# One block from attention to the last stage: the first write's weights prepared in attention's second slot, its sums inverted in attention's tail

### Which function is being tuned?

```python
def attention(qkv_in, qkv_w, pos):          # 16 heads of 32, two batches: 32 heads in the kernel
    ...
    scores = einsum('bqhd,bkhd->bhqk', q, k) / sqrt(HD)
    scores = where(mask, scores, -1e+30)
    p = softmax(scores, axis=-1)
    o = einsum('bhqk,bkhd->bqhd', p, v)
    return o.reshape(b, l, H)

def rat_write(res, y, wod_w, wab_w, wab_b, du_w, du_b):
    o_d = y @ wod_w.T
    A_B = y @ wab_w.T + wab_b
    ...
    return (hs * A_full + out * B_full).reshape(b, l, H * C)

x = x + layer(layernorm(x))                 # read, attention, rat_write, read, MLP, rat_write
x = x + ffn(layernorm(x))
```

### Which lines change?

Attention becomes a set of functions that run in one block with the write, the MLP and the rest. The clearing of semaphores moves from behind attention to ahead of it, and a second clearing is done by GpSimd during the MLP. All tiles get fixed places in one memory map. The preparation of the write's weights is called at fixed slots of attention, the sums are inverted in two halves of 16 heads, and the first two tiles' loads are issued in attention's last slots.

```diff
+def build_rest(nc, io, k, zone):
+    att = build_attention(nc, io, k, zone)
+    w1 = build_write1(nc, io, k, zone, att)
     ...
+        def _(sp):
+            def early(slot):
+                if slot == 1:
+                    w1["prepare_sync"](sp)
+            att["sync"](sp, early, lambda i: w1["sync_ahead"](sp, i))
+            w1["sync"](sp, lambda i: mlp["sync_ahead"](sp, i))
     ...
+        def _(act):
+            def early(slot):
+                if slot == 1:
+                    w1["prepare_scalar"](act)
+                if slot == 2:
+                    w1["prepared"](act)
+            att["scalar"](act, early)
     ...
+        def _(pool):
+            att["gpsimd"](pool)
+            w1["gpsimd"](pool, lambda i: mlp["gpsimd_ahead"](pool, i))
+            pool.wait_ge(mlp["mm_u"], KS)
+            for handle in renewed:
+                pool.sem_clear(handle)
     ...
+        def _(dve):
+            def early(slot):
+                if slot == 0:
+                    w1["constants"](dve)
+                if slot == 1:
+                    w1["prepare_vector"](dve)
+            att["vector"](dve, early, lambda i: w1["vector_ahead"](dve, i))
+            w1["vector"](dve)
```

Each engine's attention body calls `early(s.off)` first in its slot. The functions called:

```diff
+        def prepare_sync(sp):
+            for i in range(parts):
+                sp.dma_start(wraw[:, part], io["wo1"][:, part]).then_inc(w_in[i], 16)
+            sp.dma_start(rw[:], io["wr2"]).then_inc(rw_in, 16)
+            ...
+        def prepare_vector(dve):
+            dve.wait_ge(rw_in, 16)
+            dve.wait_ge(prep, 2)
+            dve.tensor_tensor(spf[:, HD:]..., ALU.mult).then_inc(prep, 1)
+            for i in range(parts):
+                dve.wait_ge(w_hi, i + 1)
+                dve.tensor_tensor(wl[:, part], wraw[:, part], wh[:, part], ALU.subtract).then_inc(w_lo, 1)
+            dve.wait_ge(small_in, 64)
+            dve.tensor_copy(brow[:], braw[:]).then_inc(prep, 1)
+            ...
+        def load_sums(sp, b):
+            att["stored"](sp, (b + 1) * HEADS // B)
+            sp.dma_start(sums[:, b], half_of("oS", b)).then_inc(sums_in, 16)
+        def sync_ahead(sp, i):
+            if i == 0:
+                load_sums(sp, 0)
+            if i == 1:
+                store_inverse(sp, 0)
+            if i == 2:
+                att["values_read"](sp)
+                load_outputs(sp, Step(None, 0, TILES), 0)
+                load_inverse(sp, 0)
+                att["tables_read"](sp)
+                load_state(sp, Step(None, 1, TILES), 0)
+                load_outputs(sp, Step(None, 1, TILES), 1)
         def sync(sp, after):
             def body(s, p, live):
+                if s.reg is None and s.off == 2:
+                    load_sums(sp, 1)
+                if s.reg is None and s.off == 3:
+                    store_inverse(sp, 1)
+                if s.reg is None and s.off == 4:
+                    load_inverse(sp, 1)
     ...
-            steps(sp, TILES, LAST + 1, 2, body, LAST + 2, after=after)
+            steps(sp, TILES, LAST + 1, 2, body, LAST + 2, start=2, after=after)
     ...
+            att["scores_out"](pe)
+            pe.wait_ge(w_lo, parts)
+            pe.wait_ge(ready, 7)
+            pe.wait_ge(rr_in, 16)
     ...
-            build_attention(nc, io, k)
         retire(nc, k["settled"])
-        build_middle(nc, io, k)
+        build_rest(nc, io, k, zone)
```

More of the change, by code:

```diff
@@ L989, in build_write1, with sync, body @@
-def build_write1(nc, io, k, zone):
+        def sync(sp, early, after):
+            def body(s, p, live):
+                if s.reg is None:
+                    early(s.off)
+                if live(0):
+                    if (s - 4).exists():
+                        sp.wait_ge(x_mm, count(s - 4, PK, PK))
+                    sp.sem_inc(k["settled"], 1)
+                    at = ds(s.at(HD), HD)
+                    for dst, parts in ((qa, ((0, 0), (0, 0), (0, 1))), (ka, ((1, 0), (1, 1), (1, 0)))):
+                        for j, (side, hl) in enumerate(parts):
+                            sp.dma_start(dst[j * HD:(j + 1) * HD, p, :].bitcast(F32),
+                                         io["qkT"][side, hl, at, :]).then_inc(in_[p], 16)
+                if live(2):
+                    sp.wait_ge(mt_lo, count(s - 2, 1, 1))
+                    sp.sem_inc(k["settled"], 1)
+                    slot = (s.off - 2) % RING
+                    for hl in range(2):
+                        sp.dma_start(qa[K3 + hl:K3 + hl + 1, slot, :].bitcast(F32).rearrange("o (q j) -> o q j", j=P),
+                                     mt[hl][:]).then_inc(m_in, 16)
+                if live(5):
+                    sp.wait_ge(o_ok, count(s - 5, 2, 2))
+                    sp.sem_inc(k["settled"], 1)
+                    r, at = (p + 1) % 2, ds((s - 5).at(HD), HD)
+                    for half in range(2):
+                        sp.dma_start(io["oT"][half, at, :], ot[half * HD:(half + 1) * HD, r, :])\
+                          .then_inc(o_out[r], 16)
+                    sp.dma_start(io["oS"][ds((s - 5).at(), 1), :], ot[2 * HD:VW, r, :]).then_inc(o_out[r], 16)
+            steps(sp, HEADS, LAST + 1, RING, body, LAST + 2, after=after)
@@ new lines, in stored, with tensor, scores, turn_max @@
+        def stored(sp, heads):
+            for r in range(2):
+                sp.wait_ge(o_out[r], 16 * 3 * heads // 2)
+        def tensor(pe):
+            def scores(s, p, g):
+                if g == 0:
+                    pe.wait_ge(in_[p], dma_count(s, RING, 6))
+                if due(s, QT, reduced[g - 1] if g else 0):
+                    pe.wait_ge(mx_ok, count(s, QT, reduced[g - 1] if g else 0))
+                masks = []
+                for qi, off in rows[g]:
+                    at, kk = off, 0
+                    while kk < (qi + 1) * P:
+                        n = min((qi + 1) * P - kk, 512 - at % 512)
+                        last = kk + n == (qi + 1) * P
+                        pe.matmul(psS[:, at:at + n], qa[0:K3, p, qi * P:(qi + 1) * P], ka[0:K3, p, kk:kk + n],
+                                  start=True, stop=not last)
+                        at, kk = at + n, kk + n
+                    if (qi, off) != rows[g][-1] and at % 512:
+                        mm = pe.matmul(psS[:, at - P:at], k["ident_b"][:], k["mask_b"][:], start=False, stop=True)
+                    else:
+                        masks.append(psS[:, at - P:at])
+                for out in masks:
+                    mm = pe.matmul(out, k["ident_b"][:], k["mask_b"][:], start=False, stop=True)
+                mm.then_inc(s_mm, 1)
+            def turn_max(s, slot):
+                pe.wait_ge(mx_ok, count(s - 1, QT, QT))
+                pe.transpose(psX[slot % 2][0:QT, 512:512 + P], mx[:, (slot - 1) % 2], k["ident"][:]).then_inc(mt_mm, 1)
+            def scoresT(s, slot, j):
+                if j == 0:
+                    pe.wait_ge(m_in, dma_count(s - 2, 1, 2))
+                if j == 2:
+                    pe.wait_ge(pl4_ok, count(s - 2, 1, 1))
+                    pe.wait_ge(mt_lo, count(s - 1, 1, 1))
+                elif due(s - 2, 2 * PK, 2 * (j - 1)):
+                    pe.wait_ge(exp_ok, count(s - 2, 2 * PK, 2 * (j - 1)))
+                out = psX[(slot + j) % 2]
+                for ki in packs[j]:
+                    at, q = base[ki] - base[packs[j][0]], ki * P
+                    while q < L:
+                        n = min(L - q, 512 - at % 512)
+                        pe.matmul(out[:, at:at + n], ka[0:KM_, slot, ki * P:(ki + 1) * P], qa[0:KM_, slot, q:q + n],
+                                  start=True, stop=q > ki * P)
+                        at, q = at + n, q + n
+                for ki in packs[j]:
+                    at = base[ki] - base[packs[j][0]]
+                    mm = pe.matmul(out[:, at:at + P], k["ident_b"][:], k["maskT_b"][:], start=False, stop=True)
+                mm.then_inc(x_mm, 1)
+            def values(s, r, g):
+                if g == 0:
+                    pe.wait_ge(vl_ok, count(s - 3, 1, 1))
+                if g == 3:
+                    pe.wait_ge(pl4_ok, count(s - 3, 1, 1))
+                for half, ki in blocks[g]:
+                    if half == 0:
+                        pe.wait_ge(pl_ok, count(s - 3, PK - 1, ki + 1))
+                    if ki == 0 and (s - 4).exists():
+                        pe.wait_ge(o_ok, count(s - 4, 2, half + 1))
+                    q0 = max(ki * P, half * 512)
+                    n = half * 512 + 512 - q0
+                    at = base[ki] + q0 - ki * P
+                    for part in (ph, pl):
+                        mm = pe.matmul(psO[0:VW, half, 512 - n:512], vs[:, r, ki, :], part[:, r, at:at + n],
+                                       start=(ki == 0 and part is ph), stop=(ki == (3, 7)[half] and part is pl))
+                    if ki == (3, 7)[half]:
+                        mm.then_inc(av_mm, 1)
+            pe.wait_ge(ones_ok, 2)
+            def body(s, slot, live):
+                for i in range(SG):
```

(205 more changed lines are left out.)

401 lines of the change are left out of this document (72 added, 329 removed).

### What did one profiled run look like?

The page is one execution under the profiler, slowest core; times in us unless marked ns, Lnnn a source line. Parts: engine busy times, 40 slices in busy tenths (PEclk is TensorE's granted clock), DMA queues, the critical chain, the costliest instruction groups (busy, mean ns, idle before and its releaser), DMA issues.

```text
span 2375.8 us, 34032 instructions
## 1 busy us (share of the span) xinstructions
PE 2200.8 (93%) x11560; PEld 1803.2 (76%) x11560; DVE 1333.3 (56%) x1744; ACT 1066.8 (45%) x1594; POOL 987.4 (42%) x613
## 2 busy tenths in 40 slices
PE   6999859999984999799999999998799999999999
PEld 5777736666653888688788899997678888888887
DVE  7778736777754888433333357677465265265322
ACT  3444426888883777621222346666322132122111
POOL 0111116999994778300000177873254153154110
PEclk9999967999997999899999999999899999999999
DMA  4777732333324666354553568778565465465443
GB/s 178 233 245 235 225 111 77 95 103 97 102 56 156 221 218 235 131 173 148 159 181 110 190 229 301 294 291 302 201 194 193 157 202 186 151 195 186 147 146 98
DMA packets 208614, 424.61 MB, mean 179 GB/s; under 512 B 16434, under 2 KB 131890, under 8 KB 181636
## 3 DMA queue, kind: packets, MB, share of 16 engines
q1 hardware_dynamic: 208516, 423.31, 54.2%
HBM read 284.31 MB, written 138.67 MB: 178 GB/s over the span
## 4 chain that ended last, share of the span: by engine, by line
PE 49%; DMA 8%; DVE 5%; ACT 3%; issue 2%; POOL 1%; SPq 1%; DVEq 0%; ACTq 0%
PE s_m_psG L2167 7%; PE s_m_psU L2167 7%; PE s_psF L2541 6%; PE s_psF L2543 6%; PE s_psF L2542 6%; PE s_w_psA L1751 5%; PE s_w_psB L1751 5%; DMA s_f_q<-wq 4%; DMA y<-s_f_xb 2%; PE s_w_psR L1268 1%; POOL s_f_q L2454 1%; PE s_w_psT L1783 1%; DVE s_w_ab L1529 1%; PE s_w_psB L1220 1%; DMA s_f_xl<-xnT 1%
## 5 line engine op out<-in xcount | busy, mean ns | idle before, releaser
L2541 PE MATMUL s_psF<-s_f_wh,s_f_xh 128*128 128x512 f32 x1024 | 402.3, 393 | 11.4 <-DVE s_f_xl L2420 6.6
L2543 PE MATMUL s_psF<-s_f_wh,s_f_xl 128*128 128x512 f32 x1024 | 400.2, 391 | 0.0
L985 POOL TENSOR_TENSOR s_a_pl<-s_a_pf,s_a_ph 128x1024 fp32r<-128x1024 f32 x128 | 302.0, 2391 | 22.6 <-ACT s_a_pf L950 22.5
L2416 ACT ACTIVATE s_f_xh<-s_f_xl 128x2048 fp32r<-128x2048 f32 x64 | 122.7, 1917 | 390.1 <-PE s_psF L2543 318.5
L895 DVE TENSOR_REDUCE s_a_mx<-s_psS 128x1 f32<-128x512 f32 (+7 forms) x256 | 185.1, 754 | 119.9 <-PE s_psS L825 119.5
L2514 POOL TENSOR_TENSOR s_f_xb<-s_f_xb,s_f_fb 128x512 f32<-128x512 f32 x64 | 98.8, 1543 | 358.5 <-DMA s_f_xb<-x 340.4
L2541 PEld LDWEIGHTS s_psF<-s_f_wh,s_f_xh 128*128 128x128 f32 x1024 | 193.6, 189 | 55.0 <-DVE s_f_xl L2420 9.5
L1919 POOL TENSOR_TENSOR s_w_yl<-s_w_y,s_w_yh 128x1024 fp32r<-128x1024 f32 x32 | 76.1, 2401 | 371.9 <-ACT s_w_yh L1831 371.9
L2543 PEld LDWEIGHTS s_psF<-s_f_wh,s_f_xl 128*128 128x128 f32 x1024 | 193.4, 189 | 40.9
L2420 DVE TENSOR_TENSOR s_f_xl<-s_f_xl,s_f_xh 128x2048 fp32r<-128x2048 f32 x64 | 161.2, 2519 | 80.9 <-ACT s_f_xh L2416 80.9
L2542 PE MATMUL s_psF<-s_f_wl,s_f_xh 128*128 128x512 f32 x512 | 201.2, 393 | 0.0
(11 more groups left out here) (310 smaller groups left out, 5674.3 us busy)
## 6 DMA issues: line engine op xcount, KB each, us to landing
s_f_xl<-xnT SPq DMA_DIRECT2D x64, 1024.0 KB, 5.7
s_q_xt<-xT SPq DMA_DIRECT2D x16, 1024.0 KB, 7.5
s_q_xc<-xP SPq DMA_DIRECT2D x16, 1024.0 KB, 9.5
hsD<-s_q_hs SPq DMA_DIRECT2D x16, 1024.0 KB, 4.8
s_w_hin<-hsD SPq DMA_DIRECT2D x16, 1024.0 KB, 4.9
hs<-s_w_res SPq DMA_DIRECT2D x16, 1024.0 KB, 3.9
s_m_raw<-giT SPq DMA_DIRECT2D x32, 512.0 KB, 4.4
mlpT<-s_m_mo SPq DMA_DIRECT2D x64, 256.0 KB, 2.4
```

The source lines that it names most:

```text
L985: pool.tensor_tensor(pl[:, r, cols], pf[:, j - 1], ph[:, r, cols], ALU.subtract).then_inc(pl_ok, 1)
L2541: pe.matmul(out[:], xh[:, u % 2, kt], high(c, kt), start=(kt == 0), stop=False)
L2543: mm = pe.matmul(out[:], xl[u % 3][:, kt], high(c, kt), start=False, stop=(kt == KD - 1))
```

### What were the times without the change?

| what | before |
|---|---|
| median of 3 runs | 2377.79 us (2370.19 to 2379.58) |
| profiled execution, its own time | 2377.49 us |
| its span | 2375.8 us |
| TensorE matmul busy | 2200.8 us (93%) |
| VectorE busy | 1333.3 us (56%) |
| ScalarE busy | 1066.8 us (45%) |
| GpSimd busy | 987.4 us (42%) |
| mean granted TensorE clock | 0.96 |
| attention's first matmul | at 336.21 us |
| attention's last copy out of PSUM (VectorE) | at 715.58 us, for 0.69 us |
| first load of the sums | at 723.91 us |

### Did it help?

About level: a run takes 0.47% less time than it did.

| what | before | after |
|---|---|---|
| median | 2369.34 us (2359.23 to 2379.71, 20 runs) | 2358.95 us (2350.38 to 2377.42, 20 runs) |
| ratio after to before | | 0.9953, 95% interval 0.9936 to 0.9971 |
| profiled execution, its own time | 2377.49 us | 2358.97 us |
| its span | 2375.8 us | 2357.4 us |
| TensorE matmul busy | 2200.8 us (93%) | 2194.2 us (93%) |

The kernel is 0.47% faster, about 11 us (0.0047 x 2369; by the medians alone 10.4 us, by the means 11.1). With all runs of the time before, its median is 2369.34, not the 2377.79 of the first three. The two traces lie 18.4 us apart, more than the medians: the traced execution of before took 2377.49 us, 8 us above its median.

The account below looks back on a forecast made before the run. Later stages were taken as bound by TensorE matmuls and shifting whole. The terms 23.5 + 1.5 - 5.4 - 3 - 0.5 gave 16 us, so 2377.8 - 16 = 2362 us, between 2350 and 2373.

Parts of the forecast that it names:

- the band that I had given 0.31: Whole kernel: the time after the change stays within 0.5% of the time before; chance 0.31.
- the seam: Between attention's last matmul and the write's first: sums, loads and weights ready ahead, so the write starts 23.5 us earlier.
- The clock term: Write's first twelve matmuls: if the shorter gap keeps the clock up, 1.72 us instead of 3.12, another 1.5 us gained.
- The preparation on VectorE: Attention's start: weight preparation queued ahead of the second head's maxima, TensorE waiting, all 5.4 us counted as cost.
- The clearing moved forward: Ahead of attention's first load: clearing of semaphores is not removed but moved there, costing about 3 us.
- The weight's loads ahead of the second head's: Attention's start: the weight's loads go before the second head's on the same queue, costing 0.5 us.
- SyncE's waits in the write: Write's slots 2 to 4: could delay next tiles' loads by a 15 us tile; with lower clock, about 2385 us; slower: 0.06.

### Why was the prediction right in its direction and range, and where it was off?

Predicted: 2362 us, 16 us less than the 2377.8 known then. Measured: 2358.95 us, against the 2369.3 that 20 runs give for the kernel before: about 11 us less by the ratio. So about two thirds of the move came. That the time itself came within 3 us of the forecast is partly luck: the starting point was 8.5 us too high, and the move was put 5 us too large. I had put 0.63 on faster by over 0.5%; it is faster by 0.47% (0.29 to 0.64), just inside the band that I had given 0.31.

**The main cause of the gain, the seam: right.** Before, every engine stopped between attention and the first write, while the attention sums went through memory and back and the weights were prepared. The step said that attention's end and the write's first big matmul would move together by 23.5 us, since the sums, the first loads and the weights would be ready ahead. From attention's last copy out of PSUM to that matmul group it was 28.0 us and is 3.7: 24.3 us. With the sums' trip through memory and the first loads put back behind attention's last store it was 18.0 us, and the kernel took 2363.74 us, a ratio of 0.9989 to the one before (0.9968 to 1.001). So 14.3 us of the seam's gain are that trip and those loads. The other 10.0 us are, by difference, the block ends, the clearing and the weight preparation; only 2.5 us of them, clearing, were measured alone.

**The clock term, 1.5 us: missed.** (3.12 - 1.72 is 1.4; the sum has 1.5.) I expected the write's first twelve matmuls to run at full clock behind the shorter gap. TensorE was busy 1.71 us of the 4 us ahead of them, its clock fell to the lower level (0.51 from 728 to 731), and they took 3.12 us as before. In the changed kernel's second trace they took 3.01 us, and with SyncE's waits moved 3.05. The Trainium skill, "TensorE: Matmul & The Clock Gate", section "HAM oscillation", says that long idle gaps of TensorE make the work behind them start at the lower clock. The trace agrees only in part: the twelve matmuls ran at the lower clock behind gaps, the longest 2.29 us, but the clock was still full (1.00) during the gaps, and elsewhere in the write it fell in dense stretches.

**The preparation on VectorE, 5.4 us: right mechanism, size off.** It stood ahead of the second head's maxima, and TensorE waited. But VectorE had idled 1.86 us there before, and the delay was 3.3 us, so the sum charged 2.1 us too much. With the same work laid into the gaps between the maxima, attention from first maximum to last copy took 377.2 us, against 380.7 with it in one piece.

**The clearing moved forward, 3 us: right.** With a clearing added at the same place to the kernel before, and nothing else, the start of attention lost 3.1 us, the same as in the changed kernel. That experiment also shows 2.5 us saved behind attention, so the move costs 0.6 us.

**The weight's loads ahead of the second head's, 0.5 us: not shown.** From attention's first load to its first matmul it was 5.3 us before and 5.9 in the changed kernel, and that 0.6 us stands in the account. But with the same loads in the same place it was 5.2 to 5.3 us in three other traces, among them both with SyncE's waits moved, and 6.1 in the changed kernel's second. So the term lies between nothing and 0.9 us, and what decides it stays open.

**SyncE's waits in the write: the step that failed.** I left them out of the sum and kept them as the way to end slower, with a whole tile of 15 us. So the sum had them at nothing. They bind, but by less than a tile. SyncE reaches its wait for the second half's inverses at 730.9 us, while VectorE computes them only at the end of its third tile's slot, at 752.6; for 22.7 us SyncE issues nothing, where it had been silent for 15.5 us before. The first result left 27.4 us after the write's first big matmul, not 18.4, and four tile loads bunched around it, between 754.1 and 760.5 us. With those two waits moved behind the result store of their slots, the kernel's ratio to the one before was 0.9937 and 0.9929 in two measurements, against 0.9953 and 0.9961 as changed: 6.5 us by the means, 3.5 to 9.5. That is the term missing from my sum. Attention ended 6.8 us later for all the reasons above together, and 24.3 - 6.8 - 6.5 = 11.0 us is what was measured; that it closes to the tenth is chance, as the 6.5 is uncertain by 3. The Trainium skill, "DMA: Bandwidth & Descriptors", section "Anatomy of one DMA — SWDGE (gpsimd) path", says that a transfer's wait on a semaphore is held by the issuing sequencer before dispatch and not by the DMA engines. By that rule, all later transfers of that sequencer stand behind the wait, and the trace agrees for SyncE: none between 730.90 and 753.59 us.

**What stays open.** How the bunched transfers turn into those 6.5 us is seen only in part: VectorE waits 1.3 us for the late result store, GpSimd 4.9 us for a late load of outputs (TensorE has other work in that time). Over the write, TensorE stood idle for 25.4 and 26.0 us in the two traces with the waits and for 24.5 and 24.1 us in the two without, which is 1.4 us. Part goes with the clock: within the runs of one kernel the time rises by about 1.9 us where the mean clock is lower by 0.001, and the mean was 0.9648 in the changed kernel's 32 runs and 0.9661 in the 14 with the waits moved. By my estimate from these runs that is 2.4 of the 6.5 us, and 4.1 us stay at an equal clock. Whether the bunched transfers also lower the clock wasn't tested.

### What carries over to other kernels?

When a seam is closed by making things ready ahead, price each new wait on the queue that issues the transfers: what stands behind it in program order waits too, though it needs nothing of it. Put such a wait behind the slot's loads and stores, at the point where its value exists. Work laid into a ramp that alternates between two engines costs about its time less the idle time in front of it (here 3.3 us for 5.4); cut in pieces of the gaps' size, it cost nothing that could be seen here (377.2 us against 377.7 without it).

### What did the runs show of the hardware that was not expected?

TensorE's clock fell in dense stretches of the write as well as behind gaps. In the second trace of the changed kernel it was busy 9.45 of the 10 us before the fall and all 11 us of it:

```profile
775.00:785.00 10.00, 9.45 (x71) 8.57 (x71) 9.65 (x15) 7.81 (x22) 7.84 (x9) 1.00 0.70 237
785.00:796.00 11.00, 11.00 (x50) 10.24 (x50) 9.01 (x15) 7.01 (x15) 9.17 (x7) 0.54 0.61 219
796.00:806.00 10.00, 9.65 (x69) 8.27 (x68) 5.98 (x11) 7.27 (x20) 3.28 (x6) 1.00 0.38 134
```

Such stretches differ in number between traces, and with them the time. In the write the changed kernel's first trace has one of about 10 us (from 908), its second three (from 786, 858 and 916). Two more stretches of 10 us at half the clock come to about 10 us, and the write took 9.5 us longer there. Over all its runs the changed kernel took 2350.38 us at a mean clock of 0.968 and 2377.42 us at 0.957. That scatter is larger than the change.

A copy of 16 x 512 on VectorE took 3.48 us while GpSimd filled `a_k` in its 3.51 us; in the kernel before the same copy took 0.40 us with GpSimd idle. All six traces of kernels with that copy beside the fill show 3.48 us. It fell into the wait for the first tables and cost nothing. The changed kernel:

```profile
336.08 3.51 POOL L975 MEMSET s_a_k<- 2x4096 f32 x1 [14.57 <-POOLq L123]
...
336.39 3.48 DVE L1109 COPY s_w_pick<-c_ident 16x512 f32<-16x512 f32 x1
```

The kernel before:

```profile
724.27 0.40 DVE L1089 COPY s_w_pick<-c_ident 16x512 f32<-16x512 f32 x1
```
